# The first two projection units as plain blocks, computed quarter by quarter while the tokens are still being prepared

## The edit

The first two units of chunk 0 (output columns 0 to 511 of q) leave the seven-product scheme. They are computed as plain blocks: for each quarter of the chunk (256 tokens, two tiles), 2 units x 2 output blocks x 16 matmuls of 256 columns, as soon as the quarter's two tiles are turned. TensorE's order becomes: turn two tiles, then for each quarter its four blocks with the turns of the next two tiles between them. Unit 0 is evicted by ScalarE, unit 1 by VectorE. Their weights have buffers of their own, loaded after the second and third tile of x. Tiles come in the order of the tokens, one DMA each, all from SyncE. The five operand sums are made in two halves of the tokens, and the last tile's eviction stands between the sums of the first half. The three tables of scales are turned right after tile 0 in one go and evicted together, and ScalarE runs one root on a constant at its start. The remaining units keep the scheme and are counted from the third one on.

The diff, cut to its core:

```diff
+EARLY = 2
...
+        if len(early) < EARLY:
+            early.append(un)
+        else:
+            units.append(un)
...
+    ERAW = [at("raw", [128, 4096], BF16, o * KB) for o in (178, 188)]
...
-    TILES = (0, 4, 1, 5, 2, 6, 3, 7)
...
+    def quarter(q, half, j):
+        t = X7 if (half == 0) == (q < 2) else TX
+        o = (XP[X1A] if half == 0 else XP[X2B]) * 4096 if t is X7 else half * 4096
+        o += j * 512 + q % 2 * 256
+        return t[:, o:o + 256]
+    EB = [pb4, pb5, pb6, pb7]
+    def early_bank(n, q, b):
+        return EB[(EARLY * q + n) % 4][:].bitcast(F32)[:, b * 256:(b + 1) * 256]
+    def early_dst(n, q, b):
+        un = FIRSTS[n]
+        return qkv_dst(un, b, q // 2)[:, q % 2 * 32:q % 2 * 32 + 32, :]
...
                 for k in range(8):
-                    issue_x(e, k, 0)
-                load_raw(UNITS[base])
-                load_raw(UNITS[base + 1])
-                load_ahead(0)
+                    e.dma_start(xbuf[k][:], dx[128 * k:128 * k + 128, :]).then_inc(s_x[k], 16)
+                    if k in (1, 2):
+                        e.dma_start(ERAW[k - 1][:], DW[0][FIRSTS[k - 1].pr]).then_inc(s_er[k - 1], 16)
             for k in range(2, GU0):
                 load_raw(UNITS[base + k])
-                if c == 0 and k % 2 == 1 and k < 18:
-                    store_ahead((k - 3) // 2)
-                if c == 0 and k % 2 == 0 and 4 <= k < 18:
-                    load_ahead((k - 2) // 2)
+                if c == 0 and k == 3:
+                    load_ahead(0)
+                if c == 0 and k % 2 == 1 and 5 <= k < 20:
+                    store_ahead((k - 5) // 2)
+                if c == 0 and k % 2 == 0 and 6 <= k < 20:
+                    load_ahead((k - 4) // 2)
...
+            if un.u == 0:
+                e.wait_ge(v_xs, {SB: 1, SA: 2, DAB: 3, X2B: 3, X1A: 3, S2: 4, S1: 5}[name])
+            if un.k == 0:
+                e.wait_ge(s_xo[name], 16 * un.c)
...
+        def turn(i):
+            for h in range(2):
+                e.wait_ge(a_xn, 2 * i + h + 1)
+                if i >= 2:
+                    if h == 0:
+                        e.wait_ge(a_xnt, i - 1)
+                    else:
+                        e.wait_ge(v_xnt, i - 1)
+                for j in range(8):
+                    kc = h * 8 + j
+                    ins = e.transpose(PBQ[(2 * i + h) % 4][:, j * 128:(j + 1) * 128],
+                                      xn_b[i % 4][:, kc * 128:(kc + 1) * 128], eye_b[:])
+                ins.then_inc(p_tr, 1)
+        def early(q, n, b):
+            if n == 0 and b == 0:
+                e.wait_ge(a_xnt, 2 * q + 2)
+                e.wait_ge(v_xnt, 2 * q + 2)
+            if q == 0 and b == 0:
+                e.wait_ge(s_er[n], 16)
+            if q == 1 and n == 1 and b == 0:
+                e.wait_ge(a_scl, 1)
+            if q >= 2 and b == 0:
+                if n == 0:
+                    e.wait_ge(a_qe, q - 1)
+                else:
+                    e.wait_ge(v_ce, q - 1)
+            for half in range(2):
+                for j in range(8):
+                    o = ((2 * b + half) * 8 + j) * 128
+                    ins = e.matmul(early_bank(n, q, b), ERAW[n][:, o:o + 128], quarter(q, half, j),
+                                   start=(half == 0 and j == 0), stop=(half == 1 and j == 7), skip_group_check=True)
+            ins.then_inc(p_cl, 1)
...
-            for i in range(8 if c == 0 else 0):
-                for h in range(2):
-                    g = 2 * i + h
-                    pb = PBQ[g % 4]
-                    e.wait_ge(a_xn, g + 1)
-                    if i >= 2:
-                        if h == 0:
-                            e.wait_ge(a_xnt, i - 1)
-                        else:
-                            e.wait_ge(v_xnt, i - 1)
-                    for j in range(8):
-                        kc = h * 8 + j
-                        ins = e.transpose(pb[:, j * 128:(j + 1) * 128], xn_b[i % 4][:, kc * 128:(kc + 1) * 128], eye_b[:])
-                    ins.then_inc(p_tr, 1)
             if c == 0:
+                turn(0)
                 e.wait_ge(s_scl, 48)
-                e.transpose(pS[0:128, 0:44], scl_stage[0:44, 0:128], eye_f[0:44, 0:44]).then_inc(p_scl, 1)
-                e.wait_ge(a_scl, 1)
-                e.transpose(pS[0:128, 44:88], scl_stage[0:44, 128:256], eye_f[0:44, 0:44]).then_inc(p_scl, 1)
-                e.wait_ge(a_scl, 2)
+                e.transpose(pS[0:128, 0:44], scl_stage[0:44, 0:128], eye_f[0:44, 0:44])
+                e.transpose(pS[0:128, 44:88], scl_stage[0:44, 128:256], eye_f[0:44, 0:44])
                 e.transpose(pS[0:128, 88:104], scl_stage[0:16, 256:384], eye_f[0:16, 0:16]).then_inc(p_scl, 1)
-                e.wait_ge(a_scl, 3)
-            for k in range(PER):
-                unit(UNITS[c * PER + k])
+                turn(1)
+                for q in range(4):
+                    early(q, 0, 0)
+                    early(q, 0, 1)
+                    if q < 3:
+                        turn(2 * q + 2)
+                    early(q, 1, 0)
+                    if q < 3:
+                        turn(2 * q + 3)
+                    early(q, 1, 1)
+            for k in range(EARLY if c == 0 else 0, PER):
+                unit(nth(c, k))
...
+            def x_sum(name, h):
+                def half(t, o):
+                    return view(t, o + 256 * h, [[512, 8], [1, 256]])
+                x1a, x2b = (half(X7, XP[n] * 4096) for n in (X1A, X2B))
+                x1b, x2a = half(TX, 0), half(TX, 4096)
+                dst = half(X7, XP[name] * 4096)
                 if name == DAB:
-                    e.tensor_tensor(dst, x1a, x2b, ALU.subtract).then_inc(v_xs, 1)
+                    ins = e.tensor_tensor(dst, x1a, x2b, ALU.subtract)
+                elif name == SB:
+                    ins = e.tensor_tensor(dst, x1b, x2b, ALU.add)
+                elif name == SA:
+                    ins = e.tensor_tensor(dst, x1a, x2a, ALU.add)
                 elif name == S2:
-                    e.tensor_tensor(dst, x2a, x2b, ALU.add).then_inc(v_xs, 1)
+                    ins = e.tensor_tensor(dst, x2a, x2b, ALU.add)
                 else:
-                    e.tensor_tensor(dst, x1a, x1b, ALU.add).then_inc(v_xs, 1)
+                    ins = e.tensor_tensor(dst, x1a, x1b, ALU.add)
+                if h == 1:
+                    ins.then_inc(v_xs, 1)
+            def evict_early(q):
+                e.wait_ge(p_cl, 4 * q + 4)
+                e.tensor_copy(early_dst(1, q, 0), by8(early_bank(1, q, 0)))
+                e.tensor_copy(early_dst(1, q, 1), by8(early_bank(1, q, 1))).then_inc(v_ce, 1)
             if c == 0:
                 for i in range(8):
                     stats(i)
-                    if i >= 2:
-                        evict_xnt(i - 2)
+                    if i % 2 == 0 and i >= 2:
+                        evict_xnt(i - 1)
                     scale(i)
-                evict_xnt(6)
-                x1a, x2b = X7[:, XP[X1A] * 4096:(XP[X1A] + 1) * 4096], XP[X2B] * 4096
-                e.wait_ge(a_xnt, 7)
-                e.wait_ge(v_xnt, 7)
-                e.tensor_tensor(X7[:, XP[SA] * 4096:(XP[SA] + 1) * 4096], x1a, TX[:, 4096:8192],
-                                ALU.add).then_inc(v_xs, 1)
-                e.tensor_tensor(view(X7, XP[SB] * 4096, [[512, 8], [1, 384]]), view(TX, 0, [[512, 8], [1, 384]]),
-                                view(X7, x2b, [[512, 8], [1, 384]]), ALU.add)
+                    if i % 2 == 1:
+                        evict_xnt(i - 1)
+                    elif i >= 4:
+                        evict_early(i // 2 - 2)
+                e.wait_ge(a_xnt, 6)
+                e.wait_ge(v_xnt, 6)
+                for name in (SB, SA, DAB):
+                    x_sum(name, 0)
                 evict_xnt(7)
+                for name in (S2, S1):
+                    x_sum(name, 0)
+                evict_early(2)
                 e.wait_ge(a_xnt, 8)
                 e.wait_ge(v_xnt, 8)
-                e.tensor_tensor(view(X7, XP[SB] * 4096 + 384, [[512, 8], [1, 128]]),
-                                view(TX, 384, [[512, 8], [1, 128]]),
-                                view(X7, x2b + 384, [[512, 8], [1, 128]]), ALU.add).then_inc(v_xs, 1)
-                x_sum(DAB)
+                for name in (SB, SA, DAB):
+                    x_sum(name, 1)
                 diffs(UNITS[0], 0)
                 diffs(UNITS[0], 1)
-                x_sum(S2)
-                x_sum(S1)
-            for k in range(PER):
+                for name in (S2, S1):
+                    x_sum(name, 1)
+                evict_early(3)
...
-                for i in range(8):
-                    issue_x(e, i, 1)
                 e.wait_ge(v_const, 3)
+                e.activation(root_t[:], eps_t[:], AF.Sqrt, bias=eps_t[:])
             def evict_xnt(i):
                 n = 8 * c + i
                 e.wait_ge(p_tr, 2 * n + 1)
-                col = TILES[i] % 4 * 128
```

(177 more changed lines are left out.)

4 lines of the change are left out of this document (removed).

## The program it belongs to

```python
xn = layernorm(x)                                   # over 2048 features, eps 1e-5
q, k, v = xn @ Wq.T, xn @ Wk.T, xn @ Wv.T           # 16 heads of 128; q and k rotated by position
# per token: attention between the 16 heads of that token
probs = softmax(q_heads @ k_heads.T / sqrt(128))
attn = (probs @ v_heads) @ Wo.T
gate = silu(xn @ ((wq_gate - 128) * s_gate).T)      # hidden size 5632, weights 0..255
up   = xn @ ((wq_up - 128) * s_up).T
y = x + attn + (gate * up) @ ((wq_down - 128) * s_down).T
```

## Where the time went without the edit

| | before |
|---|---|
| three timed executions, us | 2486.2, 2626.1, 2996.27 |
| the profiled execution, its own time, us | 2486.67 |
| its span on the slowest core, us | 2484.8 |
| spans of the eight cores, us | 2478.6 to 2484.8 |
| mean granted TensorE clock | 0.999 to 1.000 of full speed |
| PE busy, us (share of the span) | 2433.3 (98%) |
| DVE busy | 1699.3 (68%) |
| ACT busy | 998.1 (40%) |
| chain that ended last | PE 96%, each other entry 1% or less |

### One profiled run, no edit

How to read it: one execution, slowest core, us unless ns; L and a number is a source line. 1 busy time by engine, 2 the same in 40 slices (tenths; PEclk the granted TensorE clock), 3 DMA queues, 4 the chain that set the end, 5 groups by cost and what they waited for, 6 DMA issues and landing times.

```text
span 2484.8 us, 36146 instructions; the slowest of 8 cores (2478.6 to 2484.8 us)
## 1 busy us (share of the span) xinstructions
PE 2433.3 (98%) x11875; PEld 1129.2 (45%) x11875; DVE 1699.3 (68%) x2181; ACT 998.1 (40%) x1536; POOL 94.2 (4%) x161
## 2 busy tenths in 40 slices
PE   4999999999999999999999999999999999999998
PEld 2444444444444444444444444444444444444444
DVE  6767658757765688777655556686677457777775
ACT  5333457324444444442212234662344444444321
POOL 0000000000001100000000000000000110000000
PEclk9999999999999999999999999999999999999999
DMA  6344238442257564228762222674422652222574
GB/s 207 128 147 159 91 88 184 139 169 102 106 119 132 153 173 167 85 90 312 234 229 85 85 85 85 136 154 177 145 85 98 153 140 85 90 89 105 192 244 164
DMA packets 163523, 348.61 MB, mean 140 GB/s; under 512 B 90802, under 2 KB 123616, under 8 KB 132880
## 3 DMA queue, kind: packets, MB, share of 16 engines
q1 hardware_dynamic: 140640, 186.67, 24.7%
q0 software_dynamic: 22064, 155.45, 20.7%
q10 hardware_dynamic: 640, 4.19, 0.6%
HBM read 194.24 MB, written 61.87 MB: 103 GB/s over the span
## 4 chain that ended last, share of the span: by engine, by line
PE 96%; DVE 1%; ACT 1%; issue 1%; DMA 1%; DVEq 0%; ACTq 0%; SPq 0%
PE pq L709 49%; PE pb L709 45%; PE pb L791 1%; PE pq L814 1%; DMA X<-xop 0%; PE pb L829 0%; ACT xn_b L1419 0%; DMA xbuf<-x 0%; DVE wdf L867 0%; ACT raw L1243 0%; DVE bn L1160 0%; ACT attn L1389 0%; PE pq L829 0%; DVE bn L1133 0%; ACT stdt L1414 0%
## 5 line engine op out<-in xcount | busy, mean ns | idle before, releaser
L709 PE MATMUL pq<-X,wdf 128*128 128x512 bf16 x2880 | 644.1, 379 | 2.3 <-DMA X<-xop 2.3
L709 PE MATMUL pb<-X,wdf 128*128 128x512 bf16 x2560 | 574.7, 379 | 2.3 <-ACT snap L1283 2.3
L709 PEld LDWEIGHTS pq<-X,wdf 128*128 128x128 bf16 x2880 | 280.9, 98 | 338.6 <-issue 3.2
L709 PEld LDWEIGHTS pb<-X,wdf 128*128 128x128 bf16 x2560 | 247.6, 98 | 290.6 <-issue 4.4
L888 DVE TENSOR_TENSOR wdf<-raw 128x3072 bf16<-128x3072 bf16 (+2 forms) x184 | 341.5, 1856 | 20.0 <-DMA raw<-wq 7.6
L1243 ACT ACTIVATE raw<-raw,zp_t 128x1024 bf16<-128x1024 bf16 (+2 forms) x240 | 284.2, 1228 | 60.6 <-DVE wdf L867 60.3
L709 PE MATMUL pb<-X,raw 128*128 128x512 bf16 x1216 | 278.1, 379 | 0.6 <-ACT raw L1243 0.6
L867 DVE TENSOR_TENSOR wdf<-raw 128x2048 bf16<-128x2048 bf16 (+2 forms) x184 | 237.1, 1288 | 0.0
L709 PE MATMUL pq<-act,wdf 128*128 128x512 bf16 x1056 | 233.1, 379 | 0.0
L709 PE MATMUL pq<-X,raw 128*128 128x512 bf16 x960 | 219.8, 381 | 3.5 <-DVE X L1218 3.5
L1283 ACT ACTIVATE snap<-pq 128x512 f32<-128x512 f32 x84 | 50.2, 597 | 414.2 <-PE pq L709 374.7
(11 more groups left out here) (162 smaller groups left out, 2152.7 us busy)
## 6 DMA issues: line engine op xcount, KB each, us to landing
raw<-wg POOLq DMA_DIRECT2D x44, 1024.0 KB, 5.0
raw<-wu POOLq DMA_DIRECT2D x44, 1024.0 KB, 5.0
raw<-wd POOLq DMA_DIRECT2D x16, 1536.0 KB, 8.5
raw<-wd POOLq DMA_DIRECT2D x16, 1280.0 KB, 7.3
raw<-wq SPq DMA_DIRECT2D x16, 1024.0 KB, 6.1
raw<-wk SPq DMA_DIRECT2D x16, 1024.0 KB, 5.2
raw<-wv SPq DMA_DIRECT2D x16, 1024.0 KB, 5.1
raw<-wo SPq DMA_DIRECT2D x16, 1024.0 KB, 5.2
```

Of the source, the lines that this page charges most:

```text
L709: ins = e.matmul(bank_f(un) if bank is None else bank[banks(un)], weights(un, k, j), operand(un, name, j), start=(first and j == 0), stop= ...
```

## Timing with the edit

The kernel now needs 0.51% less time.

| | before | after |
|---|---|---|
| median of all six timed executions, us | 2487.13 | 2474.73 |
| median of those with no die disturbed, us | 2486.46 | 2473.62 |
| lowest, us | 2486.04 | 2472.75 |
| ratio, 95% interval | | 0.9949 [0.9937, 0.9961] |
| spans of the eight cores, median, us | 2481.2 | 2468.8 |

The change saves 12.8 us, 0.5%. The slowest core was core 7 before and is core 5 after, so the table compares medians of the eight cores where it can.

What follows compares the result with a forecast made beforehand. TensorE was taken to bound almost the whole kernel except the first 78 us; starting the third unit at 58.5 instead of 78.23 us saves 19 to 20 us, so 2486.7 becomes 2467 us, 8 times in 10 between 2455 and 2488.

Steps and rivals of the forecast that it cites:

- the gaps take the work although it needs more matmuls: Preparation: 256 half-width matmuls, 28.9 us in all, replace 112 taking 25.3 us; three quarters fall into TensorE's gaps.
- The old end of the two units: Kernel before, TensorE: the two units that leave the scheme, begun at 52.90 us, end at 78.23 us.
- The start of the third unit: After the plain blocks: at 58.5 instead of 78.23 us, saving 19 to 20 us, under 1%.
- the first quarter: Preparation, first two tiles' blocks: like any quarter, estimated at 9.5 to 10 us.
- A later quarter: Preparation, two tiles each: longer than 8.4 us because of evictions and waits for TensorE, estimated at 9.5 to 10 us.
- the last one: Last quarter's blocks: 7.2 us of matmuls, beginning at about 51 us and ending at about 58.5 us.
- The first two tiles stood turned: Start of the preparation, with the 1.27 us table load off the path: turned at about 22 us.
- whatever moves their start moves the end by as much: Seven-product units follow without gaps, so the 19 to 20 us saved at their start is saved at the end.
- The strongest way to the other side: Preparation: engines wait in turn, a quarter takes 16 us, time stays about 2490 us; no chance of its own given.

## Looking back

### Why the time fell by 12.8 us and not by 20

The forecast was 2467 us, 19.7 us less than before; measured were 2473.6 us, inside the range that was given (2455 to 2488).

**The main cause of the gain: the work of two units was done while TensorE otherwise waited for tiles.** With the plain blocks the third unit, the first one left in the seven-product scheme, starts at 61.78 us instead of 79.64 us (medians of the cores). Up to that start TensorE stood idle for 37.0 us before and 21.0 us after (on the slowest core of each run). With everything of the change but the plain blocks the third unit started at 77.75 us, and the kernel took 2483.8 us against 2486.2 us before. So 16.0 of the 17.9 us are the blocks', 1.9 us the rest (root table loaded early, scales turned at once, order of tiles, halved sums). This part of the prediction, that the gaps take the work although it needs more matmuls, was right.

**The old end of the two units was misread, by 1.6 us.** The prediction took 78.23 us, where a row of the chain with 64 matmuls begins, for the end of the second unit. The row holds the second unit's last 8 matmuls and then the 56 of the third. The timeline of TensorE before, on the same core, has them apart:

```profile
78.07 1.89 PE L709 MATMUL pq<-X,wdf 128*128 128x512 bf16 x8
79.80 3.62 PE L709 MATMUL pq<-X,raw 128*128 128x512 bf16 x16
```

The third unit started at 79.80 us there, at 79.64 on the median core; so the saving was forecast 1.4 us too small by this step.

**The start of the third unit was forecast at 58.5 us and came at 61.78 us.** The term that was mis-sized is the first quarter. A later quarter took 9.7 us (forecast 9.5 to 10), the last one 7.0 us (7.2). But the first took 12.4 us on the slowest core (22.92 to 35.35 us) and 11.8 at the median. The prediction gave the stage to VectorE and ScalarE and had no wait for loads in its sum; the change itself made the stage wait for DMA. The third tile of x landed behind 1 MB of weights for the blocks and the fourth behind 2 MB, and their statistics waited 2.60 and 3.12 us. With these weights loaded one tile later each, the third unit started at 59.01 us. Nearly all of that came ahead of the first block (20.6 instead of 23.3 us); the first quarter still took 11.6 us, and now the fifth tile's statistics waited for their load. So it is shown that the place of these loads costs about 2.8 us. It is not shown that a first quarter without them takes 9.7 us: no run takes the weights out of the way of all tiles. The first two tiles stood turned at 22.7 us, close to the forecast 22, and that is luck: a wait for a load that the forecast did not have is part of it.

**The step that failed: "whatever moves their start moves the end by as much".** Taking two units out of the numbering shifted other work against the units that stay. The tiles ahead (the rows of the second chunk, one tile of 128 for every two units) are counted from the first seven-product unit. The root of the eighth such tile used to fall into the last unit of k. Now it falls into the second unit of v. There TensorE also computes the scores (the small products of queries and keys) and ScalarE their exponentials, and root and exponential need different tables of functions. The root's input is ready only at 250.3 us, 3.09 us after ScalarE is free. Then come a load of 1.28 us, the root, and a second load of 1.28 us before the exponential. The next scores wait for it, TensorE stands still for 2.69 us, and on seven of eight cores the products after that run partly at the lower clock, 1.69 us more. Together that is 4.4 us. With this one root replaced by an identity of the same size the stall and the fall of the clock were gone, and the kernel took 2468.1 us instead of 2473.6. With a root of a constant put into the same unit of the kernel before, both loads appeared there too, but as they waited for nothing they fitted into ScalarE's idle time, and the time stayed (2485.6 us in one execution, against 2486.2): it takes the late input and the loads together.

In sum, by the median cores: forecast 19.7 us; plus 1.4 for the misread end, minus 3.3 for the late start, minus 4.4 for the second unit of v gives 13.4 us; measured 12.8, or 12.4 between the median spans. The misread end thus hid a part of the other two errors. The rest, 1 us or less, was not traced: the interval of the ratio is wider (9.7 to 15.7 us), and the third unit's start alone differed by 0.9 us between two executions with the same preparation.

The strongest way to the other side, quarters of 16 us from engines waiting in turn, did not come: the longest quarter of any core was 12.6 us.

The Trainium skill, in "ScalarE: Activation LUTs", section "What ACT_TABLE_LOAD costs", gives a table load about 1283 ns plus about 1380 ns of draining for each switch. This case's traces agree on the load (1.28 us) and show no draining, so a switch counts 1.28 us here: in the kernel before with the root of a constant added, the load starts 0.02 us after the exponential before it ends, and the root 0.02 us after the load.

### What to carry to other kernels

When an early stage leaves the bottleneck engine idle in pieces, work that needs only a part of the data fits in there even if a cheaper algorithm exists for the whole; count the loads that it adds to the same queue ahead of the data that the stage waits for (here 2 MB; moving them one tile later brought the third unit's start 2.8 us forward). When units are taken out of a numbered sequence, list everything that is timed by the number (background tiles, roots, stores) and look at what it now lands beside: the loss here came 190 us after the change's own stage. The same two switches of function tables cost nothing where ScalarE idled, and 4.4 us where they stood behind a late input and ahead of something that TensorE waited for.

### What the runs showed of the hardware

The stall of 2.69 us was the same on all eight cores, but the granted clock fell to 1.2 GHz behind it on seven only: on core 2 the step from these scores to the next took 3.68 us, on the others 5.3 to 5.4 us. In the run with the weights one tile later it was core 5 that was spared.

TensorE can also be slow where the granted clock in the profile reads 1.00. In the kernel before, the 16 turns of a tile take 2.1 us for every tile; in the change the first two tiles' do, and from the third tile on, with blocks between the turns, 1.06 to 1.22 us. In the kernel before, the weight loads of the first product stand 0.43 us apart, from 52.87 us on, and later ones 0.22 us; in the change, the first two groups of 8 block matmuls take 1.87 and 1.91 us, later ones 1.04 us. Each time TensorE had done only short turns with waits between them until then. What sets this pace was not tested. In the change the third unit begins at full pace, its first 56 matmuls take 12.09 us where the first unit's took 13.72 us before.
